# A padded SBUF tile with parts 128 bytes out of step, and copies by VectorE and ScalarE in place of some DMA copies

### What is the reference?

```python
def conv(x, Wq, Wk, Wv, rq, rk, rv, Gq, Gk, Gv1, Gv2):
    q = einsum('oc,ncij->noij', Wq, x); k = einsum('oc,ncij->noij', Wk, x); v = einsum('oc,ncij->noij', Wv, x)
    qk  = einsum('ncij,nchj->nihj', q, k) / sqrt(32)
    qrq = einsum('ncij,chi->nihj', q, rq) / sqrt(32)
    krk = einsum('ncij,chi->nihj', k, rk) / sqrt(32)
    weight = softmax(qk + Gq * qrq + Gk * krk, axis=3)
    return einsum('nihj,nchj->ncij', weight, Gv1 * v) + einsum('nihj,chi->ncij', weight, Gv2 * rv)

x = x + conv(layernorm(x), ...)              # layernorm over the last axis
t = x.reshape(16, 1024, 32)                  # tokens
wx = batchnorm(layernorm(t) @ W.T)           # mean and variance over all tokens of all images
y_t = sigmoid(wx_t + y_(t-1) @ V.T)          # one step for each token in turn
x = (t + y).reshape(x.shape)
```

### Which lines change?

The tile gets 32 unused elements (128 bytes) behind each of its 4 parts, so a part begins 16,512 bytes after the one before and not 16,384. Set 3 of y no longer goes through the side buffer and 4 DMAs: DVE copies its groups 0 to 2 (6 copies of 32 partitions x 512) and ACT its group 3 (2 copies). Of the weights, the parts 0 and 1 of every chunk are copied by ACT (8 copies of 32 x 1,024), and SyncE issues 8 DMAs where it issued 16. The order of ACT's work moves around that, and TensorE's waits follow.

```diff
@@ -52,7 +52,9 @@
             return ctx.enter_context(nc.semaphore(name))
 
 
-        spread4 = sb("spread4", [P, Q, G, IMG])
+
+        spread_parts = sb("spread_parts", [P, Q, G * IMG + C])
+        spread4 = spread_parts[:, :, 0:G * IMG].rearrange("p q (g k) -> p q g k", g=G)
         xin = sb("xin", [P, Q, C, C])
         y_tile = sb("y_tile", [P, COLS])
         u_tile = sb("u_tile", [P, COLS])
@@ -67,7 +69,7 @@
         att_bd = spread4[:, :, :, :].rearrange("p g q (b jp i t) -> p g q b jp i t", b=2, i=HALF, t=RUN)
         centred = rel_tile[:, :].rearrange("p (q i j) -> p q i j", q=Q, i=C)
         u = u_tile[:, :].rearrange("p (q h j) -> p q h j", q=Q, h=C)
-        turned_y = [att_tile[:, 3 * IMG:4 * IMG], u_tile[:, 3 * IMG:4 * IMG], att_tile[:, 0:IMG], att_tile[:, 3 * IMG:4 * IMG]]
+        turned_y = [att_tile[:, 3 * IMG:4 * IMG], u_tile[:, 3 * IMG:4 * IMG], att_tile[:, 0:IMG]]
         x2 = u_tile[:, :].rearrange("p (q i j) -> p q i j", q=Q, i=C)
         x2n = y_tile[:, :].rearrange("p (q i j) -> p q i j", q=Q, i=C)
         result = x2n
...
@@ -151,6 +153,8 @@
         EARLY_BANKS = [0, 1, 6, 7]
         EARLY = len(EARLY_BANKS)
         WSUM_BANK = [0, 4]
+
+        COPIED = 2
         WX_BANK = [2, 3]
 
         def wait_y(eng, q):
@@ -164,6 +168,12 @@
 
         def by_pairs(t):
             return t.rearrange("p i (jp t) -> p i jp t", t=RUN)
+
+        def y_block(q, g, b):
+            return in_pairs(spread4[group(g), q, g, :])[:, b]
+
+        def y_rows(q, g, b):
+            return by_pairs(y[group(g), q, HALF * b:HALF * (b + 1), :])
 
         def recip_of(n):
             return soft[:, 1, n // 2, HALF * (n % 2):HALF * (n % 2 + 1)].unsqueeze(2).unsqueeze(3).broadcast_to([P, HALF, C // RUN, RUN])
@@ -284,7 +294,7 @@
 
             def spread_y(q):
                 sp.wait_ge(S["y_turned_act"], 2 * (q + 1))
-                sp.wait_ge(S[f"spread_zero{q}"], 2 if q in (0, 3) else 1)
+                sp.wait_ge(S[f"spread_zero{q}"], 2 if q == 0 else 1)
                 for g in range(G):
                     sp.dma_start(spread4[group(g), q, g, :], turned_y[q][group(g), :]).then_inc(S[f"y_in{q}"], 16)
 
@@ -293,7 +303,7 @@
                 half, gs = n // 2, slice(2 * (n % 2), 2 * (n % 2) + 2)
                 sp.wait_ge(S["score_b_high" if half else "score_a"], 1)
                 sp.wait_ge(S["rel_product"], PIECES4 // 2 * (half + 1))
-                for q in range(Q):
+                for q in range(COPIED, Q):
                     sp.dma_start(spread4[group(q), gs, q, BANK * half:BANK * (half + 1)],
                                  rel_tile[group(q), IMG * n:IMG * (n + 1)].rearrange("p (g k) -> p g k", g=2)
                                  ).then_inc(S[f"att_in{half}"], 16)
@@ -319,7 +329,6 @@
             spread_y(0)
             spread_y(1)
             spread_y(2)
-            spread_y(3)
             for g in range(G):
                 sp.dma_start(rv_in[group(g), :], rv.rearrange("c h i -> c (h i)")).then_inc(S["rv_in"], 16)
             for n in range(CHUNKS):
@@ -517,8 +526,6 @@
                 wait_y(act, q)
                 if q == 2:
                     act.wait_ge(S["r_product"], 1)
-                if q == 3:
-                    act.wait_ge(S["y_in0"], 16 * G)
                 for b in range(2):
                     nc.scalar.copy(in_pairs(turned_y[q])[:, b], by_pairs(y[:, q, HALF * b:HALF * (b + 1), :])).then_inc(S["y_turned_act"], 1)
 
@@ -551,7 +558,10 @@
             turn_y(2)
             u_half(2, 0)
             u_half(2, 1)
-            turn_y(3)
+            wait_y(act, 3)
+            act.wait_ge(S["spread_zero3"], 2)
+            for b in range(2):
+                nc.scalar.copy(y_block(3, 3, b), y_rows(3, 3, b)).then_inc(S["y_copied_act"], 1)
             act.wait_ge(S["y_in1"], 16 * G)
             u_half(3, 0)
             u_half(3, 1)
@@ -564,15 +574,29 @@
             nc.scalar.preload_act_table(ACT.Exp)
             for n in range(PIECES4):
                 rel_out(n)
+            def copy_att(n):
+                half, gs = n // 2, slice(2 * (n % 2), 2 * (n % 2) + 2)
+                wait_weights(act, n)
+                act.wait_ge(S["score_b_high" if half else "score_a"], 1)
+                act.wait_ge(S["rel_product"], PIECES4 // 2 * (half + 1))
+                for q in range(COPIED):
+                    nc.scalar.copy(spread4[group(q), gs, q, BANK * half:BANK * (half + 1)],
+                                   rel_tile[group(q), IMG * n:IMG * (n + 1)].rearrange("p (g k) -> p g k", g=2)
+                                   ).then_inc(S["att_copied"], 1)
+
             score_exp(0)
             score_exp(1)
+            copy_att(0)
+            copy_att(1)
             value_out(4)
             value_out(5)
+            score_exp(2)
             value_out(6)
             value_out(7)
-            score_exp(2)
             score_exp(3)
             nc.scalar.preload_act_table(ACT.Sqrt)
+            copy_att(2)
+            copy_att(3)
 
             def sums_out(k):
                 act.wait_ge(S["wsum_product"], 1)
@@ -726,6 +750,12 @@
             ln_sum2(4)
             ln_rstd(4)
             ln_out(4)
+
+            dve.wait_ge(S["y_ready_dve"], 3)
+            dve.wait_ge(S["spread_zero3"], 2)
+            for g in range(G - 1):
+                for b in range(2):
+                    nc.vector.tensor_copy(y_block(3, g, b), y_rows(3, g, b)).then_inc(S["y_copied_dve"], 1)
 
             def early_out(n):
                 dve.wait_ge(S["early_product"], n + 1)
@@ -1085,8 +1115,10 @@
                     pe.wait_ge(S["u_half"], 2 * Q)
                 project_values(n, at, "early_product")
             pe.wait_ge(S["first_beta"], 1)
-            for q in range(Q):
+            for q in range(Q - 1):
                 pe.wait_ge(S[f"y_in{q}"], 16 * G)
+            pe.wait_ge(S["y_copied_dve"], 2 * (G - 1))
+            pe.wait_ge(S["y_copied_act"], 2)
             scores(0, range(C)).then_inc(S["score_a"], 1)
             pe.wait_ge(S["early_ready"], EARLY)
             for n in range(PIECES4):
@@ -1098,12 +1130,14 @@
             for n in range(EARLY, PIECES4):
                 project_values(n, n, "value_product")
             pe.wait_ge(S["rv_set"], 1)
-            pe.wait_ge(S["att_in0"], 16 * Q * 2)
+            pe.wait_ge(S["att_in0"], 16 * (Q - COPIED) * 2)
+            pe.wait_ge(S["att_copied"], COPIED * 2)
             for n in range(PIECES4 // 2):
                 relative_values(n)
             pe.wait_ge(S["score_sum"], CHUNKS)
             weighted_sums(0)
-            pe.wait_ge(S["att_in1"], 16 * Q * 2)
+            pe.wait_ge(S["att_in1"], 16 * (Q - COPIED) * 2)
+            pe.wait_ge(S["att_copied"], COPIED * CHUNKS)
             for n in range(PIECES4 // 2, PIECES4):
                 relative_values(n)
             weighted_sums(1)
```

More of the change, by code:

```diff
@@ L126, in metaformer_kernel @@
         names = """x_in0 x_in1 x_in2 x_in3 x_in4 wqk_in w_in r_in_s rv_in gates_in gates2_in affine_in zeros average_set
-        spread_zero0 spread_zero1 spread_zero2 spread_zero3 y_in0 y_in1 y_in2 y_in3 att_in0 att_in1
+        spread_zero0 spread_zero1 spread_zero2 spread_zero3 y_in0 y_in1 y_in2 y_copied_dve y_copied_act att_in0 att_in1 att_copied
         nought_set eps1_set eps2_set bn_eps_set ones_set blank_set turned wv_set w_spread
```

### What did one profiled run look like?

How to read it: one execution, slowest core, us unless ns; L and a number is a source line. 1 busy time by engine, 2 the same in 40 slices (tenths; PEclk the granted TensorE clock), 3 DMA queues, 4 the chain that set the end, 5 groups by cost and what they waited for, 6 DMA issues and landing times.

```text
span 139.0 us, 4748 instructions
## 1 busy us (share of the span) xinstructions
PE 104.0 (75%) x2078; PEld 76.2 (55%) x2080; DVE 92.7 (67%) x145; ACT 70.5 (51%) x154; POOL 66.7 (48%) x77
## 2 busy tenths in 40 slices
PE   0694995995689999990999599495886979999100
PEld 0331331284689999880989499441322438999100
DVE  5798927334030196897771069399999787889991
ACT  7957884940542456154600232424553399999200
POOL 8975855970000037628500099999965000007940
PEclk9999999999999999999599999999999999999985
DMA  4892660269100000058085000000000000000767
GB/s 146 257 282 19 151 150 1 55 136 224 50 5 5 5 5 2 5 121 188 5 190 122 5 0 5 5 5 0 0 0 0 0 0 0 5 0 17 203 185 201
DMA packets 8800, 9.56 MB, mean 69 GB/s; under 512 B 2316, under 2 KB 6412, under 8 KB 8780
## 3 DMA queue, kind: packets, MB, share of 16 engines
q1 hardware_dynamic: 8780, 9.26, 26.7%
HBM read 2.97 MB, written 2.10 MB: 36 GB/s over the span
## 4 chain that ended last, share of the span: by engine, by line
PE 29%; POOL 19%; DVE 18%; ACT 13%; issue 8%; SPq 5%; DMA 5%; POOLq 0%; ACTq 0%
PE ps L1006 9%; PE ps L1021 7%; POOL y_tile L428 6%; ACT warm L656 5%; PE ps L1042 5%; SPq L289 4%; POOL u_tile L422 4%; DVE xin L347 4%; POOL y_tile L434 4%; PE ps L1054 3%; DMA xin<-in_x_dram 3%; DVE y_tile L353 3%; PE ps L1030 3%; DVE stat L693 3%; ACT v_tile L656 2%
## 5 line engine op out<-in xcount | busy, mean ns | idle before, releaser
L403 POOL TENSOR_TENSOR att_tile<-att_tile,soft 128x1024 f32<-128x1024 f32 x4 | 7.7, 1935 | 23.9 <-DVE soft L754 23.9
L353 POOL TENSOR_TENSOR y_tile<-xin,u_tile 128x256 f32<-128x256 f32 (+1 forms) x7 | 7.1, 1046 | 20.8 <-DVE xin L347 20.8
L1006 PE MATMUL ps<-spread,u_tile 128*32 128x64 f32 x512 | 12.6, 252 | 3.9 <-issue 2.2
L1042 PE MATMUL ps<-spread,rv_t 128*32 128x128 f32 x256 | 12.0, 360 | 3.6 <-issue 3.6
L1006 PEld LDWEIGHTS ps<-spread,u_tile 128*32 128x32 f32 x512 | 12.1, 193 | 4.4 <-issue 4.4
L1042 PEld LDWEIGHTS ps<-spread,rv_t 128*32 128x32 f32 x256 | 10.9, 132 | 4.3 <-issue 3.9
L903 DVE TENSOR_SCALAR ps<-att_tile,bnv 128x512 f32<-128x512 f32 x15 | 11.0, 807 | 1.6 <-ACT warm L656 1.6
L1054 PE MATMUL ps<-spread,v_tile 128*32 128x64 f32 x512 | 9.1, 223 | 3.7 <-issue 3.7
L765 DVE TENSOR_TENSOR u_tile<-ps,xin 128x512 f32<-128x512 f32 x8 | 5.4, 687 | 8.5 <-PE ps L1042 8.2
L1114 PE MATMUL ps<-blank 128*128 128x512 bf16 x40 | 9.8, 379 | 1.5 <-DVE u_tile L796 1.3
L1054 PEld LDWEIGHTS ps<-spread,v_tile 128*32 128x32 f32 x512 | 8.5, 109 | 4.3 <-issue 4.1
(11 more groups left out here) (109 smaller groups left out, 232.4 us busy)
## 6 DMA issues: line engine op xcount, KB each, us to landing
spread<-rel_tile SPq DMA_DIRECT2D x16, 128.0 KB, 2.6
out_dram<-y_tile SPq DMA_DIRECT2D x8, 256.0 KB, 2.4
xin<-in_x_dram SPq DMA_DIRECT2D x3, 512.0 KB, 4.9
spread<-att_tile SPq DMA_DIRECT2D x12, 128.0 KB, 2.4
xin<-in_x_dram SPq DMA_DIRECT2D x2, 256.0 KB, 2.8
spread<-u_tile SPq DMA_DIRECT2D x4, 128.0 KB, 2.3
att_tile<-in_L_conv_rv_dram SPq DMA_DIRECT2D x4, 128.0 KB, 2.6
att_tile<-in_L_conv_rq_dram SPq DMA_DIRECT2D x1, 128.0 KB, 6.3
```

The source lines that it names most:

```text
L353: return eng.tensor_tensor(result[:, :, rows, :], back[:, at:at + P * k].rearrange("p (q i j) -> p q i j", q=Q, i=k), x2[:, :, rows, :], A ...
L1006: return nc.tensor.matmul(ps[group(q), first + j // 8, at:at + G * HALF].rearrange("p (g i) -> p g i", g=G), u[:, q, :, j], y_bd[:, q, :, ...
L1042: ins = nc.tensor.matmul(bank(4 + n % 4)[group(g), P * k:P * (k + 1)].rearrange("p (q jp t) -> p q jp t", q=Q, t=RUN), rv_t[:, ROWS * n + ...
```

### How long did it take before?

| | |
|---|---|
| time, median (range) | 140.95 us (139.19 to 141.89) |
| profiled execution, its own time / its span | 140.75 / 139.0 us |
| PE, DVE, ACT, POOL busy | 104.0, 92.7, 70.5, 66.7 us |
| mean granted TensorE clock of the span | 0.972 of full |
| PE L1006, 512 instructions | 12.6 us busy, one 252 ns |
| PE L1021 and L1042, 256 each | 10.5 and 12.0 us busy, one 327 and 360 ns |
| PE L1054, 512 | 9.1 us busy, one 223 ns |
| spread<-att_tile, the sets' DMAs (L289) | x12 on the page with x4 from u_tile, 2.4 us from issue to landing |
| spread<-rel_tile, the weights' DMAs (L297) | x16, one issue 585 / 597 / 1801 ns (min, median, max), 2.6 us from issue to landing |

### What happened to the run time?

The kernel now needs 4.2% less time.

The changed kernel took 133.93 us (median of 4 runs, 133.5 to 134.65), the kernel before 140.47 us beside it (139.19 to 141.89). The ratio is 0.9577, 95% interval 0.9523 to 0.9632: faster by 4.2%, or 6.5 us. The profiled execution had a span of 132.3 us, against 139.0.

What follows compares the result with a forecast made beforehand. TensorE, nearly unbroken, was taken as bound by when its padded tile's two inputs are whole and how fast it reads them. Terms 1.7, 2.6 and 0.7 made 5.0 us, plus 0.5 for padding: 135.4 us, 8 in 10 between 131.8 and 138.6.

Steps and rivals of the forecast that it cites:

- the two large terms: TensorE's waits for the tile's inputs: 1.7 us ahead of the scores (y), 2.6 us ahead of the relative values (weights).
- the term for the padding: In the padded tile, the four column groups may read with less conflict: 0.5 us, with no row showing the address as cause.
- The scores start when the projections end: Ahead of the scores, TensorE's wait for set 3's last DMA goes, as set 2 lands by 31 us: 1.7 us.
- The relative values start earlier: Four fewer DMA issues and ACT's copies make weights ready sooner; relative values start 2 to 3.3 us earlier, 2.6 taken.
- The clock: In the relative values, the granted clock of 0.73 should hardly fall after so short a pause: 0.7 us back.

### Why was the prediction right?

It forecast 135.4 us and a gain of 5.5; measured were 133.93 us and 6.5 us (ratio 0.9577, 0.9523 to 0.9632). The direction and the two large terms held; the term for the padding had no support in the runs.

**The main cause** is that TensorE waits less for DMA copies into the block-diagonal tile, at two places. Putting set 3 of y back on the DMA queue made the changed kernel 3.3 us slower (137.22 against 133.9), and putting all weights back made it 3.0 us slower (136.95). With the copies of y alone, the kernel before went from 140.19 to 137.96 us, and with the padding alone it stayed where it was.

**The scores start when the projections end.** The forecast was 1.7 us, the length of the wait. The stretch from the early projections to the scores went from 5.46 to 3.58 us, a gain of 1.9. The DMA page of the Trainium skill, "DMA: Bandwidth & Descriptors", section "Anatomy of one DMA — SWDGE (gpsimd) path", puts the fixed cost of one DMA at about 2.0 us, most of it the receipt of the last write, and the rest at bytes over 436 GB/s; for 128 KB that is an estimate of 2.3 us. The trace has a median of 2.4 us from issue to landing, for DMAs that SyncE issued. A copy by an engine took less: a median of 454 ns for DVE's and 628 for ACT's, where 0.6 us had been assumed for both. DVE's six ended at 27.93 us, where 29.5 was forecast. The last DMA of set 2, which the scores still need, took 3.9 us and landed at 31.09, where 31 was forecast, 0.6 us ahead of the first score.

**The relative values start earlier.** The forecast was 2.6 us, from ACT's copies ending with the first value copy about when the last DMAs land. From relative scores to relative values it went from 24.18 us to 21.48, a gain of 2.7, and to 20.97 in a second execution of the changed kernel. Most of it is the mechanism forecast: from the first issue of a weights' DMA to the last landing ahead of the relative values it was 8.2 us and is 5.9 (5.4 in the second execution), as four DMAs are to land and not eight. From that same issue to the end of the first value copy it is 5.0 us in both executions, as forecast. So the two paths are near to each other, with the DMAs the later by 1.0 and 0.4 us. The other 0.4 us was luck: the relative scores took 9.64 us and not 10.06, with the first weights that much earlier, and no term of the forecast held that. The wait itself is a poor measure, as it was 0.9 us in one execution and 2.0 in the other, though the relative values started no later: what counts is the chain through the softmax and the copies, not where TensorE spends its slack ahead of it.

**The clock.** The forecast was 0.7 us back, because so short a pause would not let it fall. The first half of the relative values went from 6.38 us at a granted clock of 0.73 (a mean over time at 2.4 GHz, 1.00, and at 1.2 GHz, 0.5) to 5.66 us at 1.00: 0.7 us. The reason given was too simple. After a pause of 2.54 us the clock stayed at 1.00 in the kernel without padding, and after 2.02 us it fell to 0.72 in the one with set 3 by DMA. In a second execution of the changed kernel it stayed at 1.00 after 2.03 us and fell to 0.72 after a later pause of 2.16 us, where the second half of the relative values then took 6.03 us and not 5.33. So the 0.7 us is what one execution shows, and another lost as much one stretch later.

**The padding: the step that failed.** The forecast counted 0.5 us for "less conflict" between the four column groups that read the tile at a time. With the padding alone the kernel before took 140.01 us against 139.79 (ratio 1.0041, 0.9977 to 1.0105). Without it the changed kernel took 134.56 us, 0.6 more than with it, inside what the runs scatter (134.26 to 137.32), and the relative scores took 9.59 us without and 9.64 with it. So no effect of the padding is shown, in the time or in the relative scores that read the tile. Two comparisons of kernels that have y's copies came out 0.6 us lower with the padding (134.56 to 133.93 us, and 137.96 to 136.95 on two chips that differed by 0.4), so half a microsecond in that company is not excluded; the relative scores show no faster reading with it.

**Where the rest came from.** The spans of the two profiled executions differ by 6.7 us:

| stretch | before | after | gain |
|---|---|---|---|
| to the first early projection | 28.54 | 28.11 | 0.43 |
| to the first score | 5.46 | 3.58 | 1.88 |
| scores, to the relative scores | 8.14 | 7.60 | 0.54 |
| to the relative values | 24.18 | 21.48 | 2.70 |
| relative values and weighted sums | 24.27 | 22.90 | 1.37 |
| to the end | 48.41 | 48.63 | -0.22 |

The first row is a landing of x that came 0.4 us earlier, ahead of the change. The third is short pauses of TensorE for which the profile names no releaser (1.17 us became 0.70, and was 0.37 in another execution of the changed kernel), which aren't put down to the change. The fourth holds the 0.4 us of the shorter relative scores. The fifth holds the 0.7 us of the clock; the other 0.7 of it is not traced to the change. So the two stretches and the clock make about 5.3 us of the 6.7 (4.9 without the shorter relative scores), near the 5.0 forecast without the padding. The 0.5 us counted for the padding brought the forecast nearer to the measured gain by luck. The remainder differs from execution to execution: the kernel before ranged from 136.58 to 142.53 us in 19 runs.

**What stays open.** Set 3 by DMA cost 3.3 us in the changed kernel, where its copies gained 2.2 us in the kernel before, and the stretch to the scores accounts for only 1.5. In the profiled execution 1.5 us more went to a lower granted clock in two later stretches (relative values 0.72 and the second norm 0.92, both 1.00 in the changed kernel). A further 0.7 us went to the scores, with longer pauses that have no named releaser. Why the clock fell is not settled; it was at 0.84 in the second norm of the kernel with y's copies alone too, so set 3 by DMA is not what it takes.

### What carries over to other kernels?

A set of small copies on one DMA queue costs its issues one after another (about 0.6 us each here) and then one landing (2.4 us in the median, 2.7 and 3.8 for the one that ended the wait in the changed kernel's two executions). Where TensorE waits for the last one, give that last set to engines that are idle at the time, and split so that both paths end together. Here ACT's path ended 0.4 to 1.0 us before the DMAs'. Two copies more at 1.06 us each would, by an estimate from these numbers, make ACT's path the later one by 1 us or more; no run tried it. Try layout changes that ride along with such a step by themselves: the padding came with a gain of 6.5 us, and the runs show no part of it as the padding's.

### What did the runs show that was not expected?

The relative scores read the same data in all kernels, yet they took 9.57 to 9.74 us in the five kernels with y's copies by DVE and ACT and 9.96 to 10.06 in the three without, padded or not; the median matmul took 308 to 321 ns in the former and 333 to 335 in the latter. It is worth 0.3 to 0.4 us of what y's copies gain. No run explains it.

While DVE copied set 3, GpSimd's small copies into the weights' tile took longer. The row of these four copies in the kernel before (min, median and max in ns):

```profile
L386 POOL COPY w_bd<-wturned x4: 258/262/786, 24.8 to 26.2; 32x96 f32<-32x96 f32 x4
```

The same row in the changed kernel:

```profile
L395 POOL COPY w_bd<-wturned x4: 343/400/785, 24.3 to 26.0; 32x96 f32<-32x96 f32 x4
```

The Trainium skill, "SBUF — State Buffer", section "Who interferes with whom", says that VectorE's copies in its two-port modes and GpSimd's instructions take turns at a shared pair of ports, each for a whole instruction. The rows agree in direction: the median of 262 ns became 400, while DVE's own copies ranged from 416 to 840 ns. It was 398 to 401 ns in all five profiles with DVE's copies, and 262 in all three without; in which mode DVE ran its copies no trace shows. It cost nothing here, as the projections that need this tile started no later.

SyncE's issues of the weights' DMAs had medians of 597 to 604 ns, but in every one of the eight profiles the longest took between 1.28 and 1.94 us.
